# A transformer block with neighbourhood attention and a mixture of experts: a PSUM bank apart for the routing, the first shared group moved into the expert stage, three taps of three convolution tiles on TensorE

## What was changed

- Convolution: tiles 1, 6 and 10 have three taps on TensorE (tile 1 had none there, tiles 6 and 10 had two). The mask of the attention is loaded here.
- Attention: the scores of two heads share a bank, so two banks hold four; the bank that this frees, `ps_r`, takes turned tokens, logits and ranks, and `ps_x` keeps projection, bias and spread. The bias is loaded ahead of the other weights, and scores no longer wait for any of them. The turned tokens, which the router needs, are also stored to `tnT_d`. The last groups of tokens follow three units apart instead of four.
- Expert stage: before the first block, TensorE takes the first 512 tokens through the shared experts (48 products), and VectorE works out the places of the first two groups.
- Last stage: seven groups instead of eight; their tokens are loaded turned, so nothing is turned here.

```diff
-    ON_PE = (MID, MID - 1)
-    PE_TILES = (5, 6, 7, 9, 10, 11)
-    by_pe = lambda i: i in PE_TILES
-    taps_of = lambda i: [t for t in range(TAPS) if t not in (ON_PE if by_pe(i) else (MID,))]
+    TWO, ROW = (MID, MID - 1), (MID, MID - 1, MID + 1)
+    ON_PE = {1: ROW, 5: TWO, 6: ROW, 7: TWO, 9: TWO, 10: ROW, 11: TWO}
+    PE_TILES = sorted(ON_PE)
+    by_pe = lambda i: i in ON_PE
+    taps_of = lambda i: [t for t in range(TAPS) if t not in ON_PE.get(i, (MID,))]
+    diags_upto = lambda k: sum(len(ON_PE[i]) for i in PE_TILES[:k])
...
+                sp.dma_start(mask[:, :, :], masks.rearrange("m p n -> p m n")).then_inc(k_in, 16)
...
+                    for m, t in enumerate(ON_PE[i]):
...
+    TURN_OF = [CC * r + 19 - max(0, r - (NT - TILES_A_STRIP)) for r in range(NT)]
+    LAST = TURN_OF[-1] + 13
...
-        ps_s = [ps(f"ps_s{b}") for b in range(3)]
+        ps_s = [ps(f"ps_s{b}") for b in range(2)]
...
-        ps_x = ps("ps_x")
+        ps_x, ps_r = ps("ps_x"), ps("ps_r")
+        HALF = CH // 2
...
+                def store_turned(r):
+                    sp.wait_ge(tnT_copied, r + 1)
+                    sp.dma_start(group_of(tnT_d, r * P, P), tnT[r % 2][:, :].rearrange("p (c t) -> p c t", t=P)).then_inc(tnT_out[r % 2], 16)
...
-                for d, src in ((mask[:, :, :], masks.rearrange("m p n -> p m n")), (wo[:, :, :], w_out), (bo[:, :], b_out),
-                               (rw[:, :, :], router_w), (rb[:, :], router_b)):
-                    sp.dma_start(d, src).then_inc(w_in, 16)
+                sp.dma_start(bo[:, :], b_out).then_inc(k_in, 16)
                 for n in range(1, 4):
                     load_values(n)
+                for d, src in ((wo[:, :, :], w_out), (rw[:, :, :], router_w), (rb[:, :], router_b)):
+                    sp.dma_start(d, src).then_inc(w_in, 16)
...
+                    wait(pe, masked, 2 * (u - 1))
                     for a in range(2):
-                        m, h = 2 * u + a, 2 * (w % 2) + a
-                        wait(pe, masked, m - 2)
-                        nc.tensor.matmul(ps_s[m % 3][:, 0:KEYS].rearrange("p (r c) -> p r c", c=K_COLS), q_tile[s % 2][:, h, t, :],
+                        h = 2 * (w % 2) + a
+                        nc.tensor.matmul(ps_s[u % 2][:, a * HALF:a * HALF + KEYS].rearrange("p (r c) -> p r c", c=K_COLS), q_tile[s % 2][:, h, t, :],
                                          k[s % 2][:, h, :, FIRST_COL[t]:FIRST_COL[t] + K_COLS], start=True, stop=True).then_inc(scored, 1)
...
-                        wait(pe, x1_done, min(r + 2, NT))
                         wait(pe, logits_read, r)
                         wait(pe, ranks_read, r - 1)
                         for c in range(CC):
                             at = slice(c * P, (c + 1) * P)
-                            last = nc.tensor.transpose(ps_x[:, at], tn[r % 2][:, at], ident)
+                            last = nc.tensor.transpose(ps_r[:, at], tn[r % 2][:, at], ident)
                         last.then_inc(tnT_done, 1)
...
-                        if tokens_at(i, 7) is not None:
-                            pe.wait_ge(logits_read, tokens_at(i, 7) + 1)
-                        if tokens_at(i, 11) is not None:
-                            pe.wait_ge(ranks_read, tokens_at(i, 11) + 1)
...
-                        if tokens_at(i, 8) is not None:
-                            pe.wait_ge(logits_read, tokens_at(i, 8) + 1)
-                        if tokens_at(i, 12) is not None:
-                            pe.wait_ge(ranks_read, tokens_at(i, 12) + 1)
+                        wait(pe, x1_done, r)
...
-                pe.wait_ge(w_in, 80)
-                pe.wait_ge(setup, 9)
-                nc.tensor.matmul(ps_x[:, :], ones[0:1, :], bo[:, :], start=True, stop=True).then_inc(bias_spread, 1)
-                pe.wait_ge(bias_copied, 1)
                 for i in range(-2, LAST):
                     if 0 <= i + 2 < UNITS:
                         score_heads(i + 2)
+                    if i == 0:
+                        pe.wait_ge(k_in, 48)
+                        pe.wait_ge(setup, 9)
+                        nc.tensor.matmul(ps_x[:, :], ones[0:1, :], bo[:, :], start=True, stop=True).then_inc(bias_spread, 1)
+                    if i == 4:
+                        pe.wait_ge(bias_copied, 1)
+                    if i == 16:
+                        pe.wait_ge(w_in, 48)
...
+                sp.dma_start(tnT[0][:, :, :], group_of(tnT_d, 0, CH)).then_inc(first_in, 16)
...
+                def shared_up(f):
+                    if f == 0:
+                        pe.wait_ge(first_in, 16)
+                    wait(pe, sh_silu, f)
+                    for c in range(CC):
+                        last = nc.tensor.matmul(ps_sg[:, :], sh_up[:, c, f * P:(f + 1) * P], tnT[0][:, c, :], start=c == 0, stop=c == CC - 1)
+                    last.then_inc(sh_gate, 1)
+                    wait(pe, sh_h, f)
+                    for c in range(CC):
+                        last = nc.tensor.matmul(ps_su[:, :], sh_up[:, c, SH + f * P:SH + (f + 1) * P], tnT[0][:, c, :], start=c == 0, stop=c == CC - 1)
+                    last.then_inc(sh_up_done, 1)
+
+                def shared_down(t):
+                    pe.wait_ge(sh_h, SC)
+                    pe.wait_ge(down_in, 16)
+                    wait(pe, sh_copied, t - 1)
+                    for f in range(SC):
+                        last = nc.tensor.matmul(ps_y[t % 2][:, :], sh_hT[:, f, t * P:(t + 1) * P], sh_down[:, f, :], start=f == 0, stop=f == SC - 1)
+                    last.then_inc(sh_down_done, 1)
+
                 def first():
+                    for f in range(SC):
+                        shared_up(f)
+                    for t in range(TILES):
+                        shared_down(t)
                     up(0, 0, expert_of(0), weights(0))
+                    pe.wait_ge(sh_copied, TILES)
...
                 def first():
+                    link(nc.vector.tensor_scalar(spare_row[:, :], k_sb[:, K_P:K_P + 1], float(NB * P), None, ALU.add))
+                    shared_hidden(0)
                     list_rows(0, 0, 1)
                     for i in range(4):
                         quarters(0, i)
+                    shared_hidden(1)
                     list_rows(1, 1, NB // Q)
+                    shared_hidden(2)
                     turn_x(0, 0)
+                    shared_hidden(3)
                     turn_x(0, 1)
+                    for g in range(PLACED):
+                        places(g)
                     gated(0, 0)
                     quarters(1, 0)
...
-                ident = k_sb[:, K_ID:K_ID + P]
-
-                def turn_tokens(t):
-                    pe.wait_ge(tn_in[t % TN], 16 * (t // TN + 1))
-                    wait(pe, tn_copied, t - 1)
-                    for c in range(CC):
-                        at = slice(c * P, (c + 1) * P)
-                        last = nc.tensor.transpose(ps_x[t % 2][:, at], tn[t % TN][:, at], ident)
-                    last.then_inc(tn_turned, 1)
-
                 def go_up(g, f):
-                    n = SC * g + f
-                    if f == 0:
...
                     last.then_inc(down_done, 1)
 
-                for t in range(TILES):
-                    turn_tokens(t)
-                for g in range(GROUPS + 1):
+                for g in range(1, GROUPS + 1):
                     for f in range(SC):
                         if g < GROUPS:
                             go_up(g, f)
-                        if g + 1 < GROUPS:
-                            turn_tokens(TILES * (g + 1) + f)
-                        if g > 0:
+                        if g > 1:
                             go_down(TILES * (g - 1) + f)
...
                 def add_shared(t):
-                    dve.wait_ge(down_done, t + 1)
                     dve.wait_ge(gathered, t + 1)
-                    nc.vector.scalar_tensor_tensor(o[t % 4][:, :], ps_y[t % 2][:, :], 0.5, o[t % 4][:, :], ALU.mult, ALU.add).then_inc(done, 1)
+                    if t < TILES:
+                        nc.vector.tensor_tensor(o[t % 4][:, :], sh[:, t, :], o[t % 4][:, :], ALU.add).then_inc(done, 1)
+                    else:
+                        dve.wait_ge(down_done, t - TILES + 1)
+                        nc.vector.scalar_tensor_tensor(o[t % 4][:, :], ps_y[t % 2][:, :], 0.5, o[t % 4][:, :], ALU.mult, ALU.add).then_inc(done, 1)
 
                 link(nc.vector.tensor_scalar(spare_row[:, :], k_sb[:, K_P:K_P + 1], float(NB * P), None, ALU.add))
-                place_rows(0)
-                for n in range(SC * (GROUPS + 1)):
-                    g, f = divmod(n, SC)
-                    if g < GROUPS:
-                        hidden(n)
-                    if f == 1 and g + 1 < GROUPS:
-                        place_rows(g + 1)
-                    if 0 <= n - AHEAD < NT:
-                        add_rows(n - AHEAD)
-                    if g > 0:
-                        add_shared(n - SC)
+                for t in range(NT):
```

(96 more changed lines are left out.)

155 lines of the change are left out of this document (68 added, 87 removed).

## The program it belongs to

```python
x = x + conv_attention(ln_over_channels(x))          # x: 512 channels, 64 x 64 image
t = tokens(x)                                         # 4096 tokens x 512
t = t + moe(ln_over_channels(t))

def conv_attention(h):
    qkv = einsum('nchw,oc->nohw', h, w_qkv)           # 1536 channels
    qkv = depthwise_conv_3x3(qkv, w_dw) + b_dw
    q, k, v = heads(qkv)                              # 8 heads of 64
    q, k = rotary(q), rotary(k)
    out = neighbourhood_attention_7x7(q, k, v)        # softmax over 49 keys of each pixel
    return einsum('nchw,oc->nohw', out, w_out) + b_out

def moe(t):
    shared = sum over 2 shared experts of (silu(t @ Wg) * (t @ Wu)) @ Wd / 2
    p = softmax(t @ router + bias);  top 6 of 64 experts, gates normalised
    # each expert takes its first 768 tokens
    sparse = sum over the 6 of gate * (silu(t @ wg[e]) * (t @ wu[e])) @ wd[e]
    return shared + sparse
```

## Where the time went without the edit

| what | before |
|---|---|
| time, median of 3 runs (lowest to highest) | 2759.39 us (2755.38 to 2763.37) |
| the profiled execution's own time | 2760.99 us |
| its span | 2759.1 us |
| TensorE (PE) busy | 2487.7 us, 90% |
| VectorE (DVE) busy | 1506.1 us, 55% |
| ScalarE (ACT) busy | 815.5 us, 30% |
| GpSimd (POOL) busy | 1367.8 us, 50% |
| a VectorE pass of the convolution, 90 of them | 4487 ns |
| products of the convolution, 768 records (two a product) | 342.8 us of TensorE |
| diagonal products, 192 records (two a product) | 85.7 us of TensorE |
| TensorE clock granted, mean | 0.955 of full |

### Its profile

How to read it: one execution, slowest core, us unless ns; L and a number is a source line. 1 busy time by engine, 2 the same in 40 slices (tenths; PEclk the granted TensorE clock), 3 DMA queues, 4 the chain that set the end, 5 groups by cost and what they waited for, 6 DMA issues and landing times. The chain is left out here.

```text
span 2759.1 us, 34431 instructions
## 1 busy us (share of the span) xinstructions
PE 2487.7 (90%) x8107; PEld 1303.5 (47%) x8108; DVE 1506.1 (55%) x2724; ACT 815.5 (30%) x1966; POOL 1367.8 (50%) x1440
## 2 busy tenths in 40 slices
PE   6589999629999988559999999999999999799999
PEld 3244444227777776324444444444444444344443
DVE  6999899944677777622222222222222222266675
ACT  3333222127565654112222222222222222211110
POOL 4000010001455555666676767666767676376654
PEclk9799999859999999669999999999999999899999
DMA  5066051464454442156855444664455655376665
GB/s 171 4 107 108 14 113 24 91 192 130 135 149 140 141 135 87 39 207 236 318 189 166 165 161 148 221 224 143 165 188 190 207 167 165 119 226 222 223 197 163
DMA packets 189043, 427.08 MB, mean 155 GB/s; under 512 B 38931, under 2 KB 68883, under 8 KB 179220
## 3 DMA queue, kind: packets, MB, share of 16 engines
q1 hardware_dynamic: 108436, 261.65, 31.2%
q0 software_dynamic: 49408, 107.66, 13.2%
q10 hardware_dynamic: 31104, 56.64, 5.5%
HBM read 301.39 MB, written 124.42 MB: 154 GB/s over the span
## 5 line engine op out<-in xcount | busy, mean ns | idle before, releaser
L1069 POOL DMA_INDIRECT xg<-tn_d,quarter x864 | 814.9, 943 | 354.2 <-issue 257.1
L1102 PE MATMUL ps_u<-w,xT 128*128 x1728 | 785.4, 597 | 28.4 <-DVE xT L1208 28.2
L1213 DVE TENSOR_TENSOR h<-sg,ps_u 128x256 f32<-128x256 f32 x216 | 90.9, 421 | 808.0 <-ACT sg L1156 808.0
L1102 PEld LDWEIGHTS ps_u<-w,xT 128*128 128x128 f32 x1728 | 313.2, 191 | 346.4 <-issue 345.9
L388 DVE SCALAR_TENSOR_TENSOR acc<-raw,tp,acc 128x4096 f32<-128x4096 f32 x90 | 403.2, 4487 | 11.3 <-ACT acc L309 8.0
L1120 PE MATMUL ps_y<-w,hT 128*128 x864 | 406.1, 592 | 1.5 <-ACT hT L1151 1.5
L242 PE MATMUL ps_q<-xn,wt 128*128 128x512 f32 x768 | 342.8, 601 | 0.0
L1304 POOL DMA_INDIRECT got<-rows_d,place x192 | 210.0, 1094 | 150.4 <-DVE o L1403 59.8
L1208 DVE STREAM_TRANSPOSE xT<-xg 128x512 f32<-128x512 f32 x216 | 239.4, 1109 | 42.9 <-DMA xg<-tn_d,quarter 24.4
L1120 PEld LDWEIGHTS ps_y<-w,hT 128*128 128x128 f32 x864 | 164.1, 190 | 207.9 <-issue 207.9
L242 PEld LDWEIGHTS ps_q<-xn,wt 128*128 128x128 f32 x768 | 145.5, 194 | 169.4 <-issue 169.1
(11 more groups left out here) (186 smaller groups left out, 2904.7 us busy)
## 6 DMA issues: line engine op xcount, KB each, us to landing
w<-in_experts SPq DMA_DIRECT2D x64, 1536.0 KB
rows_d<-y ACTq DMA_DIRECT2D x216, 256.0 KB
v<-v_win SPq DMA_DIRECT2D x64, 392.0 KB
v_win<-tmp SPq DMA_DIRECT2D x256, 56.0 KB
k<-k_d SPq DMA_DIRECT2D x8, 1792.0 KB, 12.4
xg<-tn_d,quarter POOLq DMA_INDIRECT x864
rows_d<-zero SPq DMA_DIRECT2D x10, 1024.0 KB
acc<-in_x_tok SPq DMA_DIRECT2D x32, 256.0 KB, 3.5
```

The source lines that it names most:

```text
L1069: nc.gpsimd.indirect_dma_start(out=xg[s][:, f, :], out_offset=None, in_=tn_d.rearrange("n (q c) -> (n q) c", q=QS), in_offset=bass.Indirec ...
L1102: last = nc.tensor.matmul(ps_u[s % 2][:, :], xT[s % 2][:, c * P:(c + 1) * P], w[:, bass.ds(slot, 1), c * 2 * F:(c + 1) * 2 * F].rearrange( ...
L1213: nc.vector.tensor_tensor(h[s % 2][:, :], sg[s % 2][:, :], ps_u[s % 2][:, F:2 * F], ALU.mult).then_inc(h_done, 1)
```

## On the chip

The edit saved 3.0% of the run time.

The changed kernel takes 2675.97 us (median of 4 runs, 2674.70 to 2678.26), against 2757.39 us before: 0.970 of the time, 95% interval 0.9688 to 0.9713, so 3% faster. The profiled execution spans 2676.4 us, 82.7 us less than before. Of all runs in this document one was slow (2754.64 us, with the last groups four units apart), and the median given for that kernel leaves it out.

A forecast was written before the change was run, and what follows sets the result against it. Each stage was taken to have its own limit, the last one TensorE. The terms 4 + 9 + 25 + 3 - 31 + 54 gave 64 us less: 2696 us, between 2668 and 2728.

The forecast's parts named there:

- The wait ahead of the turn: Attention units: a bank apart gives back 25 us of TensorE's 32.7 us of waiting for the next group's residual.
- The drain: After the attention units: the drain follows GpSimd's scatters and gains 3 us.
- The convolution: Convolution: four VectorE passes go (18 us), TensorE gets 40 matmuls, 7 us each for tiles 6 and 10; 4 us gain.
- The entry to attention: Start of attention: first scores wait for first strip and query copies, not mask, weights and bias; about 9 us earlier.
- The expert stage: Before the first expert block: 48 shared-group matmuls, about 43 us plus a slow-clock start, make experts start 31 us later.
- The last stage: Last stage, TensorE's: loses 48 matmuls (41 us), 128 transposes (about 19 us), most of 8 us; some 14 back: 54 us.

## Looking back

### Why the prediction was right in direction and range, and where its steps missed

The forecast was 2696 us with a range of 2668 to 2728 us; the kernel took 2675.97 us, inside the range, 20 us faster than forecast. In the profiles 82.7 us went, where the sum had 64. Two misses partly cancel, and that is luck: the attention units gave 18.6 us more than forecast, the drain behind them 13.3 us less.

**The main cause.** TensorE is what bounds the attention units and the last stage, and two parts of the change took idle time or work from it there. First, the units of the attention fell from 493.1 to 449.5 us, because turned tokens, logits and ranks got a bank of their own: TensorE no longer waits until VectorE has read the next group's projection, for the residual, out of the bank into which the normed tokens are turned, and its idle time fell from 38.0 to 2.7 us. With one bank for both, and all else as in the change but the spacing of the last groups, the units took 509.8 us against 449.1 us, and the kernel 2725 us against 2665 us. Second, the last stage fell by 55.8 us while the first expert block came 28.8 us later, net 27.0 us. With the shared group put back alone the kernel took 2698.8 us, so the move is worth about 20 us. That kernel's last stage was still 21.0 us shorter than before, 16.6 us of it the turns, which are gone as the tokens are loaded turned; but its expert blocks were 12.6 us longer, as VectorE makes the places of the first groups there (the rows that the last stage gathers for each token) and nothing hides them.

**The wait ahead of the turn: right mechanism, undersized.** The forecast read the 32.7 us of waits as the shared bank and counted 25 us of them back. The reading holds: in the kernel before, each of these 25 turns starts about 0.1 us after VectorE has read the bank. But the idle time fell by 35.3 us, and TensorE's busy time, which the forecast left as it was, fell by 8.3 us more, from 455.1 to 446.7 us for the same products (2803 and 2805 records). Part of that is the clock. With one bank for both, the same 2805 records took 464.5 us at a mean granted clock of 0.96, with the bank apart 446.7 us at 0.99; in short windows of the kernel with one bank, a wait of 1.83 us was followed by mean clocks of 0.80 and 0.77, between the levels of 1.2 and 2.4 GHz. Not every wait did this: of 27 ahead of the turn, five of 1.82 to 1.84 us were followed by 3 to 10 us at the lower level, and eight as long were not. Busy time times (1 - granted clock), summed over windows of 4 us, gives 17.9 us with one bank, 4.8 us with the bank apart, 9.3 us before the change and 4.7 us after it; so by this estimate the clock is about 13 of the 18 us and 5 of the 8 us. Which waits take the clock, and where the rest of the busy time comes from, stays open. The Trainium skill, "TensorE: Matmul & The Clock Gate", section "A second HAM failure mode: psum-queue depth-cycling", tells of a kernel that idled briefly between groups of matmuls as it went round its banks and lost throughput by the clock going down and up; the trace with one bank agrees for five of its 27 waits, with its 0.77. The Trainium skill, "Perfetto Trace Analysis", section "Optimization Strategy", reads a gap that repeats for a stretch of the kernel as a possible sign of too little SBUF or PSUM for the next tile; the trace agrees, as the 25 waits of up to 1.8 us went with a bank apart.

**The bank is paid for by the scores.** The forecast gave no price to two scores in one bank. There is one: with one bank for projection and routing, scores in pairs made the units 509.8 us, in three banks 493.3 us, the time before. With a bank apart TensorE idles 2.7 us in all the units, so little of that price can be left; no run has the bank apart and three banks for the scores.

**The drain: the step that failed.** The forecast gave the drain, the stretch from the last product with the values to the expert stage, 3 us of gain, as GpSimd's scatters bound it. They do bound it, but it became 10.3 us longer, 91.3 to 101.6 us, and the wrong step was to leave out what the new spacing does to the scatters' rows. With the last groups three units apart the residuals of the last three groups come ahead of the rows of group 28 on VectorE, while GpSimd waits 8.1 us for those rows and only then begins its last 24 scatters (31 us, most of them 1.28 us apart). With the groups four units apart, and nothing else changed, the drain took 89.6 us and the kernel 2664.9 us. That part of the change costs about 10 us.

**The convolution: undersized.** The forecast counted 4 us, since TensorE is full late in the stage; it was 9.2 us, half of the 18 us that four passes take. Tile 1 alone gave 5.4 us, with a new wait of VectorE of 3.6 us; tiles 6 and 10 added 3.9 us, with waits of 5.2 us. TensorE being full did cost something, but less than the 14 us of products that these two tiles added, which the forecast had charged in full. That VectorE had work in hand on the tiles between is argued, not shown by a run.

**The entry to attention.** Forecast 9 us, measured 12.0 us: the first scores started at 583.0 us, 10.97 us after the stage's first load, and waited for the query copies, as the forecast said. This is read from the trace; no run puts the loads back.

**The expert stage.** Forecast 31 us of delay, measured 28.8 us. The shared products began at 1139.7 us, 5.6 us after the stage did, and the first block 45.6 us later. What the forecast did not see is that VectorE's work on the places of the first groups hides behind them: with the shared group taken out of the expert stage, TensorE waited 12.1 us at the first block for them.

**The last stage.** Forecast 54 us, measured 55.8 us. TensorE's busy time fell by 57.8 us, 41.2 us by the shared group and 16.6 us by the turns (forecast 41 and 19 us); its idle time, length less busy, rose from 10.3 to 12.3 us. The forecast had given 14 us back to a longer VectorE tail and denser gathers. The tail came and cost 6.1 us: behind TensorE's last product VectorE needed 9.3 us instead of 3.2 us. The transfers of the stage became denser (211 to 239 GB/s) and held up nothing that the waits of TensorE show.

### What to carry to other kernels

A wait that repeats in a stage bound by TensorE can cost more than its length, as some of the waits here also took clock; look for two unrelated users of one bank, and for another tile that can share a bank more cheaply. When the order of a drain is changed, follow the engine that ends it: here the scatters on GpSimd waited for rows that the new order put behind other work. Work moved into idle time of one engine should be priced with what else runs in its shadow, as putting it back shows more than its own products.

### What the runs showed of the hardware

The same 2805 TensorE records of the attention units took 446.7 us with 2.4 us of idle time and 464.5 us with 45.3 us of idle time, at mean granted clocks of 0.99 and 0.96, though none of the waits was over 2.4 us. The clock did not fall with every wait: of the 27 ahead of the turn, five of 1.82 to 1.84 us were followed by 3 to 10 us at 1.2 GHz, and eight as long, thirteen shorter and one of 2.4 us were not. In the kernel with scores in three banks, with 35.8 us of waits, 1.4 us each on average, the busy time was 8 us longer than without them, at a clock of 0.98; by the estimate over windows of 4 us (6.6 against 4.8 us) the clock is about 2 us of these, and what the rest is stays open.
